# Step order at the start and the end of a 32-image dynamic convolution, with loads in one or two parts

### What is the reference?

```python
def conv(x):                       # x here is gn(x): groups of 4 channels, eps 1e-5
    f = relu(conv1x1(x, w1, b1))                     # 128 -> 32 channels
    pooled = x.reshape(N, C, 3, 32, 3, 32).max(axis=(3, 5))
    g = relu(conv1x1(pooled, w1, b1))                # 3x3 gates per image and channel
    W = wk[None, None, :, None, None] * g[:, :, None] + bk[None, None, :, None, None]
    y = grouped_conv3x3(f, W) + b_adap               # a kernel of its own for each image
    return conv1x1(y, w_fuse, b_fuse)                # 32 -> 128 channels
out = x + conv(gn(x))
```

### What was edited?

It has four parts. At the start (images 0 and 1), ScalarE takes two first totals and VectorE one, GpSimd folds the two pair sums of half 3 into one, the gates of image 1 are summed behind the last product of step 1 and in a bank of their own, and the reference of image 1 is taken ahead of the first statistics. Strip maxima come two strips later than before in the steps below 12 and one strip later below 24 (`LATE`). Loads of the halves 8 to 59 are one transfer of 2304 KB instead of two of 1152 KB (`PARTED`). In the steps from 60 ScalarE's order is another, and in the halves 59 to 62 the fields are copied in three pieces, each with its own signal (`BYPIECE`).

The diff, without most of its context lines, and without the two places where `gate_ps` becomes `gate_of(n)`:

```diff
@@ -36,6 +36,10 @@
 UPPER = HROWS // 2
+PARTED = 4
+BYPIECE = 4
@@ -52,6 +56,7 @@
 EARLY = 4
+LATE = 12
@@ -113,6 +118,7 @@
         gate_ps = c_ps[:, 3, 400:400 + TAPS + 1]
+        first_gate_ps = ab_ps[:, 3, 400:400 + TAPS + 1]
         stat_ps = c_ps[:, 3, 416:424]
@@ -178,16 +184,23 @@
+        def in_parts(h):
+            return h < SLOTS or h >= STEPS - PARTED
         def here(eng, h, first, last):
             else:
-                if first < UPPER:
+                if first < UPPER or not in_parts(h):
                     eng.wait_ge(x_loaded[h % SLOTS], loads(h))
-                if last > UPPER:
-                    eng.wait_ge(x_loaded_low[h % SLOTS], loads(h))
+                if last > UPPER and in_parts(h):
+                    eng.wait_ge(x_loaded_low[h % SLOTS], 16 if h < SLOTS else 32)
+        def gate_of(n):
+            return first_gate_ps if n == 1 else gate_ps
@@ -202,6 +215,15 @@
             return ab_ps if h == STEPS - 1 and g != 1 else c_ps
+        def by_piece(h):
+            return STEPS - 1 - BYPIECE <= h < STEPS - 1
+        def piece_copied(h, c):
+            more = sum(PIECES - 1 for i in range(h) if by_piece(i))
+            return h + 1 + more + (c if by_piece(h) else 0)
@@ -214,10 +236,13 @@
                     sp.wait_ge(x_stored[h % SLOTS], stored(h - SLOTS))
-                sp.dma_start(half(h)[:, 0:UPPER * WID], dram(x_d, h)[:, 0:UPPER * WID]
-                             ).then_inc(x_loaded[h % SLOTS], 16)
-                sp.dma_start(half(h)[:, UPPER * WID:HPIX], dram(x_d, h)[:, UPPER * WID:HPIX]
-                             ).then_inc(x_loaded_low[h % SLOTS], 16)
+                if in_parts(h):
+                    sp.dma_start(half(h)[:, 0:UPPER * WID], dram(x_d, h)[:, 0:UPPER * WID]
+                                 ).then_inc(x_loaded[h % SLOTS], 16)
+                    sp.dma_start(half(h)[:, UPPER * WID:HPIX], dram(x_d, h)[:, UPPER * WID:HPIX]
+                                 ).then_inc(x_loaded_low[h % SLOTS], 16)
+                else:
+                    sp.dma_start(half(h), dram(x_d, h)).then_inc(x_loaded[h % SLOTS], 16)
@@ -264,15 +289,19 @@
                     pool.wait_ge(first_by_dve, 1)
-                if h == 3 and j == 0:
-                    pool.wait_ge(first_by_act, 1)
-                if h == 3 and j == 1:
-                    pool.wait_ge(first_by_dve, 2)
+                if h == 3:
+                    pool.wait_ge(first_by_act, 1 + j)
                 nc.gpsimd.tensor_tensor(sums[h % 2][:, j * SUMPIX:(j + 1) * SUMPIX], quarter(h, 2 * j),
+            def fold_pair():
+                pool.wait_ge(summed, 2 * EARLY)
+                nc.gpsimd.tensor_tensor(sums[1][:, 0:SUMPIX], sums[1][:, 0:SUMPIX], sums[1][:, SUMPIX:2 * SUMPIX],
+                                        ALU.add).then_inc(summed, 1)
             def sums_before(h):
-                return 2 * min(h, EARLY) + 3 * max(h - EARLY, 0)
+                return 2 * EARLY + 1 + 3 * (h - EARLY)
@@ -324,6 +353,7 @@
                 pair(h, 1)
+            fold_pair()
             for t in range(1, STEPS):
@@ -352,14 +382,16 @@
-            def first_total():
-                act.wait_ge(summed, 3)
-                part = sums[1][:, 0:SUMPIX]
-                nc.scalar.activation(part, part, ACT.Copy, accum_out=stats_of(0)[:, 1:2]).then_inc(first_by_act, 1)
+            def first_total(j):
+                act.wait_ge(summed, 3 + j)
+                part = sums[1][:, j * SUMPIX:(j + 1) * SUMPIX]
+                nc.scalar.activation(part, part, ACT.Copy, accum_out=stats_of(0)[:, 1 + j:2 + j]
+                                     ).then_inc(first_by_act, 1)
                 wait(act, totalled, h - HALVES)
-                act.wait_ge(summed, 2 * EARLY + 3 * (h + 1 - EARLY))
+                act.wait_ge(summed, 2 * EARLY + 1 + 3 * (h + 1 - EARLY))
                 part = sums[h % 2][:, 0:SUMPIX]
@@ -382,6 +414,11 @@
                 act.wait_ge(b_summed, t + 1)
+                if by_piece(t):
+                    for c in range(PIECES):
+                        nc.scalar.activation(fields[t % 2][:, c * TPIX:(c + 1) * TPIX], ab_ps[:, c, 0:TPIX],
+                                             ACT.Copy).then_inc(fields_ready, 1)
+                    return
                 nc.scalar.activation(fields[t % 2][:].rearrange("p (c w) -> p c w", c=PIECES),
@@ -389,15 +426,28 @@
                 square(h, 1)
-            first_total()
+            first_total(0)
+            first_total(1)
             square(2, 0)
                 ahead = HALVES <= t and t + AHEAD - 1 < STEPS
-                if ahead and t % HALVES == 1:
+                end = t >= STEPS - AHEAD - 1
+                if ahead and t % HALVES == 1 and not end:
                     total(t + AHEAD - 1)
                 take_f(t)
+                if end:
+                    if ahead:
+                        total(t + AHEAD - 1)
+                    take_st(t)
+                    if t + AHEAD < STEPS:
+                        square(t + AHEAD, 0)
+                    take_fields(t)
+                    if t + AHEAD < STEPS:
+                        square(t + AHEAD, 1)
+                    continue
                 if t + AHEAD < STEPS:
@@ -418,15 +468,14 @@
-            def first_total(k):
-                part = sums[0][:] if k == 0 else sums[1][:, SUMPIX:2 * SUMPIX]
-                dve.wait_ge(summed, 2 if k == 0 else 4)
-                nc.vector.tensor_reduce(stats_of(0)[:, 2 * k:2 * k + 1], part, AX.X, ALU.add
-                                        ).then_inc(first_by_dve, 1)
+            def first_total():
+                dve.wait_ge(summed, 2)
+                nc.vector.tensor_reduce(stats_of(0)[:, 0:1], sums[0][:], AX.X, ALU.add).then_inc(first_by_dve, 1)
             def second_total(k):
-                dve.wait_ge(summed, 2 * (HALVES + k + 1))
-                nc.vector.tensor_reduce(stats_of(1)[:, k:k + 1], sums[k][:], AX.X, ALU.add).then_inc(totalled, 1)
+                dve.wait_ge(summed, 6 if k == 0 else 2 * EARLY + 1)
+                part = sums[0][:] if k == 0 else sums[1][:, 0:SUMPIX]
+                nc.vector.tensor_reduce(stats_of(1)[:, k:k + 1], part, AX.X, ALU.add).then_inc(totalled, 1)
@@ -475,24 +524,35 @@
                                                ALU.add).then_inc(c_added, 1)
+            def strips_due(t, g):
+                late = 2 if t < LATE else 1 if t < 2 * LATE else 0
+                return max(3 * EARLY, min(3 * (t + AHEAD) + g - late, 3 * STEPS))
+            def strips(t, g):
+                before = strips_due(t, g - 1) if g > 1 else strips_due(t - 1, 3)
+                for s in range(before, strips_due(t, g)):
+                    strip_maximum(s // 3, s % 3)
+                    if s % STRIPS == STRIPS - 1:
+                        pool_maxima(s // STRIPS)
             pool_maxima(0)
-            first_total(0)
-            first_total(1)
+            first_total()
             take_zbias()
+            take_ref(1)
             take_stats(0)
-            take_ref(1)
             strip_maximum(2, 0)
                 n, k = t // HALVES, t % HALVES
-                ahead = t + AHEAD < STEPS
                 if t == 0:
@@ -506,34 +566,32 @@
                 add(t - 1, 0)
-                if ahead:
-                    strip_maximum(t + AHEAD, 0)
+                strips(t, 1)
                 product(t - 1, 1)
                 add(t - 1, 1)
-                if ahead:
-                    strip_maximum(t + AHEAD, 1)
+                strips(t, 2)
                 product(t - 1, 2)
-                if k == 1 and n + 1 < N:
+                if k == 1 and 1 < n + 1 < N:
                     take_gates(n + 1)
                 add(t - 1, 2)
-                if ahead:
-                    strip_maximum(t + AHEAD, 2)
-                if ahead and (t + AHEAD) % HALVES == 1:
-                    pool_maxima((t + AHEAD) // HALVES)
+                if t == 1:
+                    take_gates(1)
+                strips(t, 3)
                 r, rows = AUNITS[u]
+                if u == 0 or by_piece(t - 1):
+                    wait(pe, fields_ready, piece_copied(t - 1, u))
                 if u == 0:
-                    wait(pe, fields_ready, t)
                     pe.wait_ge(fold_ready, n + 1)
@@ -579,8 +637,9 @@
                 to = c_banks(h, g)
+                if g == 0 or by_piece(h):
+                    pe.wait_ge(fields_ready, piece_copied(h, g))
                 if g == 0:
-                    pe.wait_ge(fields_ready, h + 1)
                     pe.wait_ge(tapw_ready, h // HALVES + 1)
@@ -601,8 +660,8 @@
                 if m == 0:
-                    pe.wait_ge(first_by_act, 1)
-                    pe.wait_ge(first_by_dve, 2)
+                    pe.wait_ge(first_by_act, 2)
+                    pe.wait_ge(first_by_dve, 1)
                 wait(pe, totalled, HALVES * m)
@@ -626,12 +685,12 @@
             pe.wait_ge(zb_ready, 1)
+            sum_ref(1)
```

(13 more changed lines are left out.)

### Where does the old version spend its time?

The page is one execution under the profiler, slowest core; times in us unless marked ns, Lnnn a source line. Parts: engine busy times, 40 slices in busy tenths (PEclk is TensorE's granted clock), DMA queues, the critical chain, the costliest instruction groups (busy, mean ns, idle before and its releaser), DMA issues.

```text
span 741.2 us, 14400 instructions
## 1 busy us (share of the span) xinstructions
PE 626.5 (85%) x5738; PEld 258.3 (35%) x5738; DVE 688.1 (93%) x555; ACT 572.6 (77%) x700; POOL 571.7 (77%) x420
## 2 busy tenths in 40 slices
PE   1889999999999888888888888888888888888894
PEld 0333333333333333333333333333333333333341
DVE  6899999999999999999999999999999999999955
ACT  6778898888888877878877878878788778788730
POOL 6779888898887888877779777779777788777710
PEclk9999999999999999999999999999999999999998
DMA  9998999999999999999999999999999999999878
GB/s 360 423 349 334 400 422 423 423 430 425 425 431 426 426 430 426 427 429 428 426 426 426 423 426 427 420 423 422 424 429 420 421 416 412 421 424 419 359 288 295
DMA packets 38547, 303.54 MB, mean 410 GB/s; under 512 B 7568, under 2 KB 14032, under 8 KB 14928
## 3 DMA queue, kind: packets, MB, share of 16 engines
q1 hardware_dynamic: 38336, 302.48, 98.2%
q10 hardware_dynamic: 144, 0.13, 0.1%
HBM read 151.60 MB, written 150.99 MB: 408 GB/s over the span
## 4 chain that ended last, share of the span: by engine, by line
DMA 59%; DVE 22%; issue 7%; PE 5%; POOL 3%; SPq 2%; ACT 1%; DVEq 0%; POOLq 0%; ACTq 0%
DMA x_out<-x_sb 55%; DVE x_sb L476 12%; DVE strip_max L437 8%; DMA x_sb<-x_in 4%; POOL sums L285 2%; SPq L219 1%; PE ab_ps L564 1%; PE ab_ps L575 1%; PE c_ps L587 1%; SPq L217 1%; PE ab_ps L547 1%; DVE stats L429 1%; DVE stats L424 1%; PE ab_ps L555 0%; ACT f_sb L373 0%
## 5 line engine op out<-in xcount | busy, mean ns | idle before, releaser
L476 DVE SCALAR_TENSOR_TENSOR x_sb<-c_ps,zbias,x_sb 128x1536 f32<-128x1536 f32 x190 | 342.1, 1801 | 7.3 <-PE c_ps L587 7.3
L437 DVE TENSOR_REDUCE strip_max<-x_sb 128x3 f32<-128x1536 f32 x192 | 332.5, 1735 | 0.3 <-DMA x_sb<-x_in 0.3
L285 POOL TENSOR_TENSOR sums<-sums,x_sb 128x1152 f32<-128x1152 f32 x120 | 317.3, 2644 | 12.9 <-DMA x_sb<-x_in 0.2
L351 ACT ACTIVATE squares<-x_sb,ref 128x2304 bf16<-128x2304 f32 x128 | 282.9, 2210 | 39.7 <-DMA x_sb<-x_in 35.1
L285 POOL TENSOR_TENSOR sums<-x_sb 128x1152 f32<-128x1152 f32 x60 | 159.7, 2662 | 78.2 <-DMA x_sb<-x_in 75.1
L587 PE MATMUL c_ps<-fields,tapw 32*128 32x384 f32 x1520 | 180.3, 531 | 13.1 <-DVE x_sb L476 12.4
L547 PE MATMUL ab_ps<-x_sb,w_fold 128*32 128x480 f32 (+2 forms) x1536 | 157.6, 536 | 27.3 <-ACT fields L385 26.4
L373 ACT ACTIVATE f_sb<-ab_ps,fbias 128x480 f32<-128x480 f32 (+1 forms) x192 | 115.7, 631 | 58.6 <-PE ab_ps L547 55.1
L575 PE MATMUL ab_ps<-s_sb,const_sb 32*128 32x384 f32 x1152 | 137.7, 488 | 12.9 <-ACT s_sb L380 12.9
L564 PE MATMUL ab_ps<-f_sb,stw 128*32 128x392 f32 x1152 | 139.4, 497 | 6.5 <-ACT f_sb L373 6.5
L575 PEld LDWEIGHTS ab_ps<-s_sb,const_sb 32*128 32x128 f32 x1152 | 71.8, 184 | 71.2 <-ACT s_sb L380 34.5
(11 more groups left out here) (49 smaller groups left out, 225.2 us busy)
## 6 DMA issues: line engine op xcount, KB each, us to landing
x_sb<-x_in SPq DMA_DIRECT2D x124, 1152.0 KB, 16.1
x_out<-x_sb SPq DMA_DIRECT2D x60, 2304.0 KB, 21.5
x_out<-x_sb SPq DMA_DIRECT2D x12, 768.0 KB, 4.8
x_sb<-x_in SPq DMA_DIRECT2D x6, 768.0 KB, 8.2
const_sb<-const_in SPq DMA_DIRECT2D x1, 352.5 KB, 10.7
const_sb<-const_in ACTq DMA_DIRECT2D x1, 128.0 KB, 4.8
w_sb<-w_in SPq DMA_DIRECT2D x1, 64.0 KB, 10.7
vec_sb<-vec_in SPq DMA_DIRECT2D x1, 2.5 KB, 11.1
```

Source lines behind the costliest of these rows:

```text
L285: nc.gpsimd.tensor_tensor(to, quarter(h, 0) if j == 1 else to, quarter(h, j), ALU.add).then_inc(summed, 1)
L351: nc.scalar.activation(squares[:], half(h)[:, j * QPIX:(j + 1) * QPIX], ACT.Square, bias=ref[:, m:m + 1], scale=-1.0, accum_out=stats_of(m ...
L437: nc.vector.tensor_reduce(strip_max[:, p, :], blocks, AX.XY, ALU.max).then_inc(maxed, 1)
L476: nc.vector.scalar_tensor_tensor(part, c_banks(h, g)[:, :, 0:GPIX], zbias[:], part, ALU.add, ALU.add).then_inc(c_added, 1)
```

### How fast was the old version?

| what | before |
|---|---|
| median time | 742.3 us |
| time of the profiled execution | 743.02 us |
| its span in the profile | 741.2 us |
| busy: PE / VectorE (DVE) / ScalarE (ACT) / GpSimd (POOL) | 85% / 93% / 77% / 77% |
| mean transfer rate over the span | 410 GB/s |
| chain that ended last: transfers / VectorE / TensorE | 59% / 22% / 5% |
| bytes moved | 303.54 MB |

### What happened to the run time?

New time over old: 1.0164, so slower.

The changed kernel takes 755.33 us (median of five runs, 754.28 to 755.65), the kernel before 742.62 us beside it: ratio 1.0164, 95% interval 1.0148 to 1.018. It is slower by 12 us. The profiled execution took 755.04 us, its span is 753.2 us.

What follows compares the result with a forecast made beforehand. The prediction took the kernel to be held by its transfers at 424 GB/s. With 4.3 us off at the start, 0 in the middle and -1 to +1 us at the end, 742.3 became 738.0 us, between 733.5 and 742.0 us.

Steps and rivals of the forecast that it cites:

- The first store comes 4 us sooner, the following ones about 3 us, and 4 to 5 us return at the start: Start: shorter totals, postponed maxima and later gates bring stores sooner; 4 to 5 of 7.0 us lost at low rates return.
- this term of the sum, 4.3 us: Start, 37 to 74 us: the time returned by earlier stores, taken off 742.3 us.
- VectorE's waits in the middle let it follow.: Start term, looking to the middle: VectorE has waits there, so it can keep up with the earlier stores; no size of its own.
- the way to slower at 744.6 us: Six images: late maxima make PE wait 1.9 us, VectorE 1.1 us; unhidden with later landing, 6.6 us more; slower given 0.09.
- the rival: The strongest way to slower: waits for late pooled maxima and later load landing not hidden, 744.6 us; slower given 0.09.
- The slack that was to hide it: Middle, six images: waits for late pooled maxima counted as hidden; 6.6 us come on top if they and later landing are not.
- A load in one transfer costs nothing.: Middle: a load lands whole, 2.7 us after its upper half landed before; the queue's backlog hides that, counted 0.
- The end brings between -1 and +1 us.: End: ScalarE's last total comes behind the bias pass; what this frees, the next wait for the total takes back.
- Copying fields by pieces gains little.: End: PE is busy 18.6 of 18.7 us; the 1.13 us copy runs beside 0.9 us of PE's own work.

### Why was the prediction wrong?

The prediction was 738.0 us, between 733.5 and 742.0 us; measured were 755.3 us. The main cause of the outcome is the postponement of strip maxima by two places in the steps below 12. It puts an image's pooled maxima behind VectorE's second add, so TensorE idles 2.0 to 2.5 us for each of five images, and behind four of these waits its granted clock falls to 0.50 for the next matmuls. Put into the kernel before alone it costs 11 us (754.4 against 743.2 us); taken out of the changed kernel it gives 11 us back (744.5 us); with one place of lateness instead of two the kernel takes 742.0 us.

- *The first store comes 4 us sooner, the following ones about 3 us, and 4 to 5 us return at the start.* The first store was near it (3.1 us), the term was not. GpSimd's sums, which the prediction itself named as the gate of step 2, begin 1.05 us sooner (45.73 against 46.78 us). With the strips in their old places the load that the kernel before issues at 74.9 us comes 0.3 us sooner, and the one that it issues at 239.5 us 0.8 us sooner. So this term of the sum, 4.3 us, was too large: no more than 0.8 us is shown to be back by 240 us. That kernel's lead grows to 3.6 us only by the last load, in a stretch in which its loads go in one transfer, which is another difference. In the changed kernel itself no lead reached the end.
- *"VectorE's waits in the middle let it follow."* This is the step that failed and decided the outcome. The prediction had seen that TensorE would wait 1.9 us and VectorE 1.1 us in each of six images, named it as the way to slower at 744.6 us, and then set its price at zero in the sum. The waits were 2.0 to 2.5 us, and VectorE's 1.4 to 2.4 us. More than that, the price stopped at the wait. The wait leaves TensorE idle, the clock falls, and the 1x1 convolution that follows takes 4.7 us instead of 2.5 us; these images take 24.2 to 25.7 us. With ten small matmuls in the wait, and the wait itself untouched, the clock stays at 1.00, an image takes 22.65 us and the kernel 747.8 us. So about 8 of the 12 us go with the clock, a term that was in neither the sum nor the rival.
- *The slack that was to hide it.* An image took 21.1 us of compute and 22.3 us of transfers before. That is some 1.1 us of slack for each image, which could have been read from the trace; a wait of 2.5 us doesn't fit into it even at full clock (22.65 us), and with the clock down it is exceeded by 1.9 to 3.4 us.
- *A load in one transfer costs nothing.* Right: with all loads in two transfers the changed kernel takes 754.8 us. It may even bring something that the end took back: with one transfer the last load is issued 2.1 us sooner (688.2 against 690.3 us, one profiled execution of each).
- *The end brings between -1 and +1 us.* The mechanism was right, what the earlier bias pass frees the wait for the total takes back, but the size was off: 2.9 us are lost, by the run with the old order of ScalarE alone put back (752.4 us). The wait of TensorE for the last total grew from 0.19 to 2.31 us, and the clock fell here too (projection 3.87 us instead of 2.18 us). Where the clock didn't fall behind that same wait, as with all loads in two transfers, the end lost 0.6 us, which the range holds. So here, too, the price that was missing is mostly the clock's.
- *Copying fields by pieces gains little.* The runs don't separate it.

Not tried: the changed kernel with both the late strips and the end's order taken out. From 744.5 us less 2.9 us one would estimate 741.6 us. The runs of the changed kernel without late strips scatter more (742.0 to 747.8 us in ten runs) than those of the kernel before beside them (742.5 to 744.9 us), so a gain of 1 us isn't shown by any run here.

### What carries over to other kernels?

Before work is put off, follow its result to the engine that consumes it and compare the moment it is due with the slack of one period, compute against transfers, not with idle time added up over the kernel. A wait on TensorE has a second price behind the first, so look at the granted clock in the stretch behind each wait of some microseconds; here that price was the larger one. And where one strip late is free (742.0 us) and two cost 11 us, the place in the order decides, not the amount of work moved.

### What did the runs show of the hardware?

Behind idle stretches of TensorE of 1.9 to 2.5 us the granted clock mostly fell to 0.50 for some microseconds, and 21 records of the 1x1 convolution took 4.39 us instead of 2.28 us. The length of the stretch alone doesn't tell whether it falls. It fell behind one of 1.52 us (in the kernel with one strip late, at 61.0 us), and stayed at 1.00 behind one of 1.96 us in the changed kernel (at 71.0 us) and behind two of 2.31 us in front of the last total (with all loads in two transfers, and with one strip late). In the kernel before, whose gaps from 17 us on are 1.7 us at most, it stayed at 1.00 until the last stores. Ten matmuls of 96 columns in the gap, 1.84 us together, kept it at 1.00 as well. A matmul of 96 columns in float32 took 0.17 to 0.18 us in such a row, so a filler has to be measured before it is sized. Loads of 2304 KB in one transfer and in two of 1152 KB moved nearly the same rate: 428 GB/s from 240 to 667 us with one, 425 GB/s with two, in one profiled execution of each. Over 427 us these 3 GB/s make 3 us.
